# The order of the attention mask on VectorE and GpSimd

### What does this kernel compute?

```python
scores = jnp.einsum('bhid,bhjd->bhij', q, k) / np.sqrt(dh)
attn = jax.nn.softmax(scores, axis=-1)
for r in range(Wv.shape[0]):
    v_r = (src @ Wv[r] + bv[r]).reshape(Bb, Nn, h, dh).transpose(0, 2, 1, 3)
    mask = (adj_matrix == r)[:, None]
    out = out + jnp.einsum('bhij,bhjd->bhid', attn * mask, v_r)
```

### What was edited?

In the attention's fast path, VectorE takes its half of the mask as the first thing of each unit, ahead of the copy of turned maxima, the reductions and the normalising. GpSimd's half now waits for VectorE's half of the same unit, beside the waits it had (among them both exponentials of the unit).

```diff
@@ mask_pair, GpSimd
                 pool.wait_ge(exp_done, (b * UNITS + u + 1) * 2)
+                pool.wait_ge(mask_done, b * UNITS + u + 1)
                 pool.wait_ge(mask_ready, (b + 1) * NMASK)
@@ step, VectorE
                     early = nats and u % CH < CH - 1
+                    if not general:
+                        mask_unit(b, p, u, 0, 0, first)
                     half_of_maxima(u)
...
                         if u > 0:
                             read_b(b, p, u - 1, first, last)
-                        mask_unit(b, p, u, 0, 0, first)
                         if early:
                             take_nat(n, g, nats[1])
```

### Where does the old version spend its time?

The page is one execution under the profiler, slowest core; times in us unless marked ns, Lnnn a source line. Parts: engine busy times, 40 slices in busy tenths (PEclk is TensorE's granted clock), DMA queues, the critical chain, the costliest instruction groups (busy, mean ns, idle before and its releaser), DMA issues. The chain is left out here.

```text
span 1352.5 us, 23502 instructions
## 1 busy us (share of the span) xinstructions
PE 1191.9 (88%) x7244; PEld 600.9 (44%) x7244; DVE 983.0 (73%) x2170; ACT 758.1 (56%) x1129; POOL 696.7 (52%) x464
## 2 busy tenths in 40 slices
PE   5599999999999999999999856999659999999995
PEld 2123233333323332333233314777536677677674
DVE  2588888888988888888888824555247777878762
ACT  2356675666666666656675524555246657557551
POOL 4257666676676676667766335555102233333342
PEclk9999999999999999999999977999879999999998
DMA  4815536534752555265435013222132232222210
GB/s 108 147 40 101 97 89 112 85 93 86 132 86 83 96 103 96 88 109 91 99 76 85 17 35 95 93 79 71 52 114 96 81 94 86 92 93 75 81 47 24
DMA packets 88186, 115.82 MB, mean 86 GB/s; under 512 B 9664, under 2 KB 61248, under 8 KB 88128
## 3 DMA queue, kind: packets, MB, share of 16 engines
q1 hardware_dynamic: 88128, 115.12, 38.0%
HBM read 81.54 MB, written 33.55 MB: 85 GB/s over the span
## 5 line engine op out<-in xcount | busy, mean ns | idle before, releaser
L295 POOL TENSOR_TENSOR masked_f<-probs_f,maskT_f 128x1024 f32<-128x1024 f32 x128 | 309.2, 2420 | 221.9 <-ACT probs_f L389 190.9
L484 DVE TENSOR_REDUCE row_max_f<-nat_ps_f 128x1 f32<-128x512 f32 x512 | 325.5, 681 | 70.5 <-PE nat_ps_f L675 68.8
L389 ACT ACTIVATE probs_f<-st_ps_f 128x1024 f32<-128x1024 f32 x256 | 251.3, 1023 | 91.4 <-PE st_ps_f L688 90.2
L515 DVE TENSOR_TENSOR masked_f<-probs_f,maskT_f 128x1024 f32<-128x1024 f32 x128 | 232.8, 1819 | 5.6 <-issue 3.3
L675 PE MATMUL nat_ps_f<-k_stack_f,q_stack_f 96*128 96x512 bf16 x512 | 174.1, 399 | 56.0 <-DVE row_max_f L484 34.7
L675 PEld LDWEIGHTS nat_ps_f<-k_stack_f,q_stack_f 96*128 96x128 bf16 x512 | 40.1, 98 | 243.6 <-DVE row_max_f L484 171.9
L705 PE MATMUL out_ps_f<-masked_f,v_stat_f 128*32 128x512 f32 x1024 | 142.9, 608 | 2.1 <-POOL masked_f L295 2.0
L705 PE MATMUL out_ps_f<-probs_f,v_stat_f 128*32 128x512 f32 x1024 | 139.6, 618 | 0.5
L688 PE MATMUL st_ps_f<-q_stack_f,k_stack_f 99*128 99x512 bf16 x512 | 134.4, 381 | 0.4
L277 POOL TENSOR_SCALAR adj_is_f<-adj_in_f 128x512 bf16<-128x512 int32 x64 | 124.2, 1942 | 4.9 <-DMA adj_in_f<-in_adj 4.9
L1598 DVE SCALAR_TENSOR_TENSOR g_tm<-g_a_ps,g_col,g_a 128x512 f32<-128x512 f32 x128 | 86.9, 742 | 25.4 <-ACT g_col L1424 17.2
(11 more groups left out here) (140 smaller groups left out, 1940.1 us busy)
## 6 DMA issues: line engine op xcount, KB each, us to landing
adj_in_f<-in_adj SPq DMA_DIRECT2D x16, 1024.0 KB, 5.6
g_neg<-neg SPq DMA_DIRECT2D x32, 512.0 KB, 3.4
part<-qk_part_f SPq DMA_DIRECT2D x16, 768.0 KB, 3.3
q_stack_f<-part SPq DMA_DIRECT2D x96, 128.0 KB, 6.4
k_stack_f<-part SPq DMA_DIRECT2D x96, 128.0 KB, 7.1
neg<-neg_out_f SPq DMA_DIRECT2D x16, 512.0 KB, 10.8
x_in_f<-in_x SPq DMA_DIRECT2D x16, 256.0 KB, 2.9
attn<-attn_sb_f SPq DMA_DIRECT2D x16, 256.0 KB, 2.1
```

Source lines behind the costliest of these rows:

```text
L295: nc.gpsimd.tensor_tensor(masked[:, u % 2, 2:4, :], probs[:, u % 2, 2:4, :], maskT[p][:, 0, u % CH, :].rearrange("p (a n) -> p a n", a=1). ...
L389: nc.scalar.activation(probs[:, u % 2, 2 * pair:2 * pair + 2, :], st_ps[:, 2 * pair:2 * pair + 2, :], ACT.Exp, scale=SCALE).then_inc(exp_d ...
L484: nc.vector.tensor_reduce(row_max[:, g, k // 2, c:c + 1], nat_ps[:, j, :], AX_X, ALU.max).then_inc(nat_used, 1)
L515: nc.vector.tensor_tensor(masked[:, slot, 2 * pair:2 * pair + 2, :], probs[:, u % 2, 2 * pair:2 * pair + 2, :], maskT[p][:, r, u % CH, :]. ...
```

### What were the times without the change?

| | |
|---|---|
| median of three runs | 1349.72 us (1345.15 to 1354.04) |
| profiled execution, its own time | 1354.29 us |
| its span | 1352.5 us |
| busy in the span: TensorE, VectorE, ScalarE, GpSimd | 1191.9, 983.0, 758.1, 696.7 us |
| busy from 400 to 600 us: TensorE, VectorE, ScalarE, GpSimd | 185.98, 171.51, 127.17, 136.64 us of 200 |
| TensorE's granted clock, 400 to 600 us | 1.00 |
| TensorE's own waits for VectorE's reductions (100 to 860 us) | 30.1 us |

### Faster or slower?

Run time went up by 3.4%.

| | before | after |
|---|---|---|
| median | 1348.93 us (4 runs) | 1394.89 us (4 runs, 1393.56 to 1397.25) |
| ratio | | 1.034, 95% interval 1.030 to 1.038: slower |
| profiled execution, its own time and span | 1354.29, 1352.5 us | 1393.56, 1391.8 us |
| busy in the span: TensorE, VectorE, ScalarE, GpSimd | 1191.9, 983.0, 758.1, 696.7 us | 1196.4, 927.2, 757.2, 632.2 us |
| busy from 400 to 600 us, same order | 185.98, 171.51, 127.17, 136.64 us | 176.16, 147.22, 119.87, 110.15 us |

What follows compares the result with a forecast made beforehand. In attention, TensorE is busy 186 of 200 us, VectorE 172. A cost of 3.4 us a batch less 2 us back nets 1.4 us slower, some 20 us in all: 1368 us, range 1330 to 1392.

Steps and rivals of the forecast that it cites:

- The freed time on VectorE: Attention stage: VectorE's half of the mask falls from a median of 1.76 to 1.21 us, freeing some 0.6 us a unit.
- GpSimd's later start: Attention units: GpSimd's half starts only slightly later, and TensorE reads the product a unit later, so that wait is hidden.
- What comes back: Last unit of a head group: TensorE's 0.92 us stall behind mask and reductions goes; with smaller shares elsewhere, 2 us a batch.
- smaller shares: Units other than the last of a head group: unsized small gains, counted within the 2 us a batch that comes back.
- What it costs: Units with an early maximum: reductions stand behind mask and exponential, 0.6 to 1.1 us in four units, 3.4 us a batch.
- The strongest way to the other side: Attention loop: VectorE's lost 0.6 us a unit holds it; most TensorE waits for reductions go, about 2 us a batch: 1318 us.

### Why the direction was right and the size was not

**The cause of the slowdown.** A batch is one graph, cut into eight units. VectorE's reductions came to stand behind its mask, and the mask behind the exponential, in the units where those reductions are what TensorE needs next. TensorE's own waits for them rose from 30.1 to 70.8 us, and the time by 46 us. The order alone, without GpSimd's new wait, took 1395.8 us. When only the first pair of reductions was put ahead of the mask again in units 1, 2, 5 and 6, those waits were 1.1 us and the kernel took 1313.3 us, 82 us less than with the change.

**The freed time on VectorE.** The step that its mask would fall from 1.76 to about 1.21 us was right (1.225 us). With GpSimd's wait alone the kernel took 1332.5 us against 1351.9, so running the halves one after the other is worth 19 us with the old order. With the new order alone the time was no different from that of the two together: there GpSimd's half starts late enough by itself that the wait adds nothing. That GpSimd's later start would cost nothing also held (TensorE waited 1.5 us for it).

**What comes back.** The forecast took 2 us a batch for the stall behind the last unit of a head group and smaller shares. Everything that the change gains is seen with the bad order taken out: 1348.9 to 1313.3 us, 36 us over sixteen batches, or 2.2 us each. The size of this term was right. Its place was right in part: the stall went behind the last unit of the batch (the next unit 0 is 1.4 us shorter), while behind the last unit of the other head group nothing came back.

**What it costs, the step that failed.** The forecast took 0.6 to 1.1 us in each of four units, 3.4 us a batch. Measured, it is 82 us over sixteen batches, 5.1 us each. For three of the units the size was right: with unit 6 taken out of the new order, the kernel took 1354.5 us, which leaves 41 us for units 1, 2 and 5, or 0.86 us a unit. Unit 6 was mis-sized: one unit's timeline (unit 2's) was taken for four. It costs 2.2 us (35 us when, of these four, it alone has the new order) to 2.5 us (40 us when it alone is put back) where about 0.85 was taken. Those 1.4 to 1.7 us a batch, 22 to 27 us in all, are nearly the whole gap. The forecast's own terms, 1.4 us over sixteen batches, give 1372 us rather than the 1368 stated, 23 us below the measured 1395. A smaller slip changes little: a batch took 46.1 us before, and not about 48.

**Why unit 6 is dearer.** Only there does ScalarE apply the key bias of a later graph (0.69 and 0.68 us) between the scores and the exponential. The exponential starts 0.7 us later for it. The mask that waits for this exponential then meets GpSimd's first split of that graph's projection, and took 2.35 us. In the kernel before, the reductions started 1.28 us behind the first scores and did not wait for either. In the new order both delays come in front of them (4.68 us), and TensorE stood still for 2.25 us. With the bias moved behind the exponential the mask took 1.23 us, unit 6 went from 8.16 to 6.41 us, and the kernel from 1394.9 to 1363.7 us. The trace of the kernel before has both delays in its unit 6 (bias at 467.80, mask of 1.66 us beside the split), so they could have been read ahead of the forecast. The move of the bias was tried in the changed kernel alone, so a part of these 31 us that it would also give without the change is not excluded.

**A second effect in unit 6, TensorE's clock.** After the 2.25 us in which TensorE stood still, its next work ran slowly. These are rows of busy time of the kernel after by stretch (us; busy of TensorE, its weight loads, VectorE, ScalarE, GpSimd; granted clock; share and rate of DMA):

```profile
440.00:445.30 5.30, 3.04 (x19) 0.99 (x17) 2.96 (x3) 4.04 (x5) 2.61 (x2) 1.00 0.00 0
445.30:449.00 3.70, 3.66 (x19) 1.07 (x20) 3.10 (x9) 0.00 (x0) 1.64 (x1) 0.54 0.00 0
449.00:453.00 4.00, 3.76 (x39) 1.52 (x36) 1.81 (x2) 3.79 (x4) 0.86 (x1) 1.00 0.00 0
```

The granted clock is 0.54 behind the stall, which is 1.2 GHz for nearly all of it, and 1.00 around it. The gather there took 1.94 us in place of 1.07. This happened in 8 of the 14 batches that have the projection work in unit 6. In the other 6 the granted clock stayed at 1.00 behind the same stall, and unit 6 took 7.79 or 7.80 us each time. In the 8 the units 6 and 7 together took 1.2 to 2.5 us more, 11.6 us in all. With unit 6's mask put back behind its first reductions, with the bias moved, and in the kernel before, the clock stayed at 1.00 there in all 14 batches.

So unit 6's 40 us divide. Its length with the clock at 1.00 is 7.79 us, against 5.90 with its mask put back: 1.9 us over 14 batches, 26 us, is the wait, and 11.6 us are the clock. The rest, 2 us, is within what runs differ by. The 31 us of the moved bias divide in the same way: 7.79 to 6.44 us over 14 batches is 19 us, and the clock 11.6. The forecast had no term for the clock, and about half of what it lacked in unit 6 lies there. Why the clock fell in some batches and not in others, behind a stall of the same length, stays open.

**The strongest way to the other side.** The forecast gave 1318 us if the reductions caught up in every unit. They did not with the mask first, but with the first reductions kept ahead of it the kernel reached 1313.3 us.

### What carries over to other kernels?

When an instruction is moved forward in an engine's order, price what now stands behind it by the moved instruction's own wait as well as its length, and do so in each unit of the period: the extra work around a single unit made that unit nearly half of this loss. Work on which the bottleneck engine waits next goes ahead of work that is read a unit later. Two halves that hold each other up can be run one after the other for a gain when the later one has slack, here 19 us for one wait. And a stall of the bottleneck engine can cost more than its own length, here 11.6 us in a lower clock behind it.

### What did the hardware show that was not expected?

VectorE's mask did not run slower beside GpSimd. It waited. In the timeline of the kernel before, GpSimd's half in unit 2 is this row:

```profile
446.72 2.14 POOL L295 TENSOR_TENSOR masked_f<-probs_f,maskT_f 128x1024 f32<-128x1024 f32 x1 [1.25 <-ACT probs_f L389]
```

It ends at 448.86, and VectorE's half, started at 447.39, ends at 449.95, 1.09 us later. In unit 6 after the change GpSimd's split ends at 443.60 and the mask at 444.69, again 1.09 us later, where a mask alone takes 1.22 us in all. The Trainium skill says in "SBUF — State Buffer", section "Who interferes with whom", that a VectorE operation with both inputs in SBUF contends with GpSimd's reads, and that whichever issues first holds the port while the other blocks. The traces agree where GpSimd's instruction has two inputs: in the kernel before, all 80 masks that the timeline shows to have started inside its half of the mask or one of its two splits ended 1.07 to 1.09 us after it, whatever their length (1.22 to 3.15 us). They don't agree for GpSimd's comparison of the adjacency, which also reads SBUF but has one input. These two rows are of the kernel before:

```profile
437.10 1.49 POOL L277 TENSOR_SCALAR adj_is_f<-adj_in_f 128x512 bf16<-128x512 int32 x1
...
437.38 1.41 DVE L515 TENSOR_TENSOR masked_f<-probs_f,maskT_f 128x1024 f32<-128x1024 f32 x1
```

The mask ends only 0.20 us after the comparison. All 12 masks that started inside one took 1.24 to 1.41 us. So a mask beside GpSimd's half or a split is priced by when that instruction ends, and not by a slower rate; beside the comparison it lost at most 0.2 us.

TensorE's granted clock fell to 0.54 for 3.7 us behind a stall of 2.25 us on one engine's wait, inside a stage whose mean clock from 400 to 600 us is 0.98. Behind the same stall it fell in 8 of 14 batches and not in the other 6.
